# A layer norm's variances as 112 rows by 16 columns, an early root, and the first input load in two halves

### Which function is being tuned?

```python
def _layernorm(x, axis=-1, eps=1e-05):
    m = jnp.mean(x, axis=axis, keepdims=True)
    v = jnp.var(x, axis=axis, keepdims=True)
    return (x - m) / jnp.sqrt(v + eps)

x = x + linear_attention(_layernorm(x))             # norm 0
x = x + cross_attention(_layernorm(x), ctx_1024)    # norm 1, ctx (32, 1500, 128)
x = x + mixture_of_experts(_layernorm(x))           # norm 2
x = x + retention(_layernorm(x))                    # norm 3
x = x + cross_attention(_layernorm(x), ctx_1024)    # norm 4
x = x + feed_forward(_layernorm(x))                 # norm 5
```

### What does the change do?

The reciprocal roots are 112 partitions x 16 columns: each of the 16 tiles of 112 rows is loaded as the weights and multiplied by one column of 1/128. Spreading takes, for each tile, its column of roots broadcast over 128 columns as the weights and the identity as the moving side. A root of one element stands at the head of each norm on ScalarE. The matrix of 1/128 is loaded first, with a semaphore of its own, x in two halves after it; the wait for the other weights of the first layer comes later on TensorE and VectorE. Three of the four semaphore increments behind the sums of weighted values are gone.

```diff
+SUMS_AWAITED = ((1, 1),)
...
+        early = sb("early", 1, 1)
...
-        rstd = sq[:, :CW]
+        rstd = sb("rstd", UW, TILES)
...
-            sp.dma_start(x[:], d["xT"]).then_inc(S["x_in"], 16)
+            sp.dma_start(w["ones_mean"][:], d["ones_mean"]).then_inc(S["w_first"], 16)
+            for i in range(2):
+                half = slice(i * ROWS // 2, (i + 1) * ROWS // 2)
+                sp.dma_start(x[:, half], d["xT"][:, half]).then_inc(S[f"x_in{i}"], 16)
...
-                    r = mm(bank(4)[32 * c:32 * c + 32, :CW], w["ones_mean"][:, 0:32], sq[:, cs(c)], start=True, stop=True)
+                    for t in range(TPC * c, TPC * (c + 1)):
+                        r = mm(bank(4)[0:UW, t:t + 1], sq[:, t * UW:(t + 1) * UW], w["ones_mean"][:, 0:1], start=True, stop=True)
...
-                    mm(bank(5 + c % 2)[:, :CW], w["ident"][:, 32 * c:32 * c + 1].broadcast_to([UW, D]), rstd[0:UW, :],
-                       start=True, stop=True).then_inc(S["wide_ready"], 1)
+                    for i in range(TPC):
+                        t = TPC * c + i
+                        r = mm(bank(5 + c % 2)[:, i * UW:(i + 1) * UW], rstd[:, t:t + 1].broadcast_to([UW, D]), w["ident"][:],
+                               start=True, stop=True)
+                    r.then_inc(S["wide_ready"], 1)
...
-                    m.then_inc(S[f"sums_done{r}{half}"], 1)
+                    if (r, half) in SUMS_AWAITED:
+                        m.then_inc(S[f"sums_done{r}{half}"], 1)
...
-            weights(pe, "w_self0")
-            pe.wait_ge(S["x_in"], 16)
-            norm(0, lambda c: None)
+            pe.wait_ge(S["w_first"], 16)
+            norm(0, lambda c: pe.wait_ge(S[f"x_in{c // 2}"], 16), lambda: weights(pe, "w_self0"))
...
+                nc.scalar.activation(early[:], w["eps"][0:1, :], ACT.Sqrt)
...
-                nc.scalar.activation(rstd, bank(4)[:, :CW], ACT.Sqrt, bias=w["eps"][:]).then_inc(S["std_ready"], 1)
+                nc.scalar.activation(rstd[:], bank(4)[0:UW, 0:TILES], ACT.Sqrt, bias=w["eps"][0:UW, :]).then_inc(S["std_ready"], 1)
...
-                V.reciprocal(rstd, rstd).then_inc(S["rstd_ready"], 1)
+                V.reciprocal(rstd[:], rstd[:]).then_inc(S["rstd_ready"], 1)
...
+            norm(0)
             weights(dve, "w_self0")
-            dve.wait_ge(S["x_in"], 16)
-            norm(0)
             linear_attention()
```

More of the change, by code:

```diff
@@ L188, in build @@
         S = {n: sem(n) for n in (
-            "x_in", "w_self0", "w_cross0", "w_moe", "w_self1", "w_cross1", "w_ffn",
+            "x_in0", "x_in1", "w_first", "w_self0", "w_cross0", "w_moe", "w_self1", "w_cross1", "w_ffn",
             "mean_ready", "cen_ready", "sq_ready", "var_ready", "std_ready", "rstd_ready", "wide_ready", "xn_ready",
@@ L208, in build @@
             S.update({n: sem(n) for n in (f"{name}{i}" for i in range(count))})
-        S.update({n: sem(n) for n in ("sums_done00", "sums_done01", "sums_done10", "sums_done11")})
+        S.update({n: sem(n) for n in (f"sums_done{r}{half}" for r, half in SUMS_AWAITED)})
         weights_of = {
-            "w_self0": ["ones_mean", "eps", "ident", "a0_wq", "a0_wk", "a0_wv", "a0_wo", "a0_bo", "one", "headmask"],
+            "w_self0": ["eps", "ident", "a0_wq", "a0_wk", "a0_wv", "a0_wo", "a0_bo", "one", "headmask"],
             "w_cross0": ["c0_wq", "c0_bq", "c0_wk", "c0_bk", "c0_wv", "c0_bv", "c0_wo", "c0_bo",
```

### Where does the old version spend its time?

One profiled execution on the slowest core, in us unless ns is written; L12 is line 12 of the kernel. 1 busy time (PEld: TensorE's weight loads), 2 busy tenths in 40 slices (PEclk: granted clock), 3 DMA queues, 4 the chain that ended last, 5 costly groups with the idle time before them and its releaser, 6 DMA issues.

```text
span 1913.6 us, 59976 instructions
## 1 busy us (share of the span) xinstructions
PE 1767.7 (92%) x25472; PEld 1190.5 (62%) x25472; DVE 1306.6 (68%) x2281; ACT 1197.9 (63%) x1777; POOL 873.9 (46%) x360
## 2 busy tenths in 40 slices
PE   6968999999999999986898868999999999999988
PEld 4735666677666666763343536776666667766663
DVE  5765777777777777764233466777777777777752
ACT  2136777777777777761333236777777777777753
POOL 3155555566655556610000353665655556565500
PEclk8888999999999999997899979999999999999999
DMA  3044656555556665530000055555555655555510
GB/s 90 1 112 112 149 145 142 142 129 128 128 144 145 143 144 130 129 94 1 0 0 32 9 141 135 132 128 128 140 147 144 143 132 128 128 139 146 132 32 19
DMA packets 80214, 207.86 MB, mean 109 GB/s; under 512 B 17560, under 2 KB 20640, under 8 KB 79904
## 3 DMA queue, kind: packets, MB, share of 16 engines
q1 hardware_dynamic: 80160, 207.07, 44.6%
HBM read 54.51 MB, written 0.92 MB: 29 GB/s over the span
## 4 chain that ended last, share of the span: by engine, by line
PE 85%; DVE 7%; ACT 3%; issue 3%; DMA 1%; POOL 0%; SPq 0%; POOLq 0%; DVEq 0%; ACTq 0%; PEldq 0%
PE turned L483 18%; PE sums L497 17%; PE ring L477 13%; PE ring L451 9%; PE ring L457 7%; DVE bankmax L1045 4%; PE sums L682 3%; PE sums L489 3%; PE ring L503 2%; PE turned L694 2%; ACT pT L806 1%; DVE pT L970 1%; PE ring L385 1%; PE turned L396 1%; PE ring L694 1%
## 5 line engine op out<-in xcount | busy, mean ns | idle before, releaser
L1045 DVE TENSOR_REDUCE bankmax<-ring 128x2 f32<-128x1000 f32 x768 | 903.2, 1198 | 274.5 <-PE ring L477 274.2
L806 ACT ACTIVATE pT<-turned 128x1344 f32<-128x1344 f32 x512 | 660.7, 1291 | 235.3 <-PE turned L483 229.8
L483 PE MATMUL turned<-qstack,kstack 128*128 128x112 bf16 x6144 | 395.8, 215 | 13.2 <-ACT pT L806 12.7
L483 PEld LDWEIGHTS turned<-qstack,kstack 128*128 128x128 bf16 x6144 | 320.6, 99 | 101.0 <-issue 50.3
L497 PE MATMUL sums<-pT,v 128*32 128x112 f32 x12288 | 349.3, 262 | 4.5 <-ACT pT L806 2.8
L477 PE MATMUL ring<-kstack,qstack 64*64 64x500 bf16 x3072 | 301.1, 395 | 45.0 <-DVE bankmax L1045 28.0
L497 PEld LDWEIGHTS sums<-pT,v 128*32 128x32 f32 x12288 | 287.6, 110 | 52.6 <-issue 40.8
L1245 POOL TENSOR_TENSOR kroom<-kT,w_zero 128x1500 bf16<-128x1500 f32 x64 | 172.0, 2687 | 270.9 <-DMA kstack<-kroom 243.4
L1238 POOL TENSOR_TENSOR qstack<-qall,w_mask 128x896 bf16<-128x896 f32 (+1 forms) x64 | 107.6, 1681 | 316.2 <-PE turned L483 259.6
L812 ACT CAST qstack<-sums 2x224 bf16<-2x224 f32 (+1 forms) x512 | 171.5, 335 | 103.4 <-PE sums L489 100.4
L477 PEld LDWEIGHTS ring<-kstack,qstack 64*64 64x64 bf16 x3072 | 91.7, 103 | 220.2 <-issue 195.0
(11 more groups left out here) (210 smaller groups left out, 1390.3 us busy)
## 6 DMA issues: line engine op xcount, KB each, us to landing
kstack<-kroom SPq DMA_DIRECT2D x768, 187.5 KB, 5.2
ctx_room<-ctxT_dram SPq DMA_DIRECT2D x64, 750.0 KB, 5.4
qall<-cT SPq DMA_DIRECT2D x12, 336.0 KB, 6.1
kroom<-m_w_dram SPq DMA_DIRECT2D x1, 1024.0 KB
ctx_room<-m_w_dram SPq DMA_DIRECT2D x1, 1024.0 KB
x<-xT_dram SPq DMA_DIRECT2D x1, 896.0 KB, 4.6
outT_dram<-x SPq DMA_DIRECT2D x4, 224.0 KB, 1.9
kroom<-f_w_dram SPq DMA_DIRECT2D x2, 256.0 KB, 3.3
```

Source lines behind the costliest of these rows:

```text
L483: r = mm(turned_scores[0:KW, kt // TPC, kt % TPC * UW:(kt % TPC + 1) * UW], kstack[:, h, u, AT[kt]:AT[kt] + KW], qstack[h][:, u, :, :], st ...
L806: nc.scalar.activation(pT[:, u].rearrange("p t q -> p (t q)").rearrange("p (j c) -> p j c", j=KC), turned_scores[0:KW, :, :TPC * UW], ACT. ...
L1045: V.tensor_reduce(bankmax[:, at:at + 2, j], ring[:, banks, :KCW], AX.X, ALU.max).then_inc(S[f"max_done{i}{j}"], 1)
```

### How fast was the old version?

| what | value |
|---|---|
| device time, median of 3 | 1915.04 us |
| profiled execution: its time, its span | 1915.56 us, 1913.6 us |
| TensorE busy | 1767.7 us (92%) |
| chain that ended last: TensorE, VectorE, ScalarE, issue | 85%, 7%, 3%, 3% |
| norm 0: first mean matmul starts, last product starts | 7.71, 25.30 us |
| norm 1: last squares' sums start, spreading starts, last product starts | 98.61, 103.54, 107.08 us |
| norm 2: first squares' sums start, last product starts | 881.53, 892.86 us |
| chain: sums of weighted values, L497 | 17% |

### What did the forecast say?

It took each norm as a serial chain of TensorE, VectorE and ScalarE with nothing hiding the waits. Gains of 7.8 (norms 2, 3, 5) + 5.5 (norm 0) - 2 (norms 1, 4) = 11 us gave 1904; predicted 1905, range 1898 to 1912 us.

### Faster or slower?

About level: a run takes 0.46% more time than it did.

The kernel with the change took 1923.36 us (median of six runs, 1915.0 to 1930.0) against 1914.09 us before (six runs, 1912.12 to 1916.69): ratio 1.0046, 95% interval 1.0028 to 1.0064. It is 0.46% slower, some 9 us.

A forecast was written before the change was run, and what follows sets the result against it.

The forecast's parts named there:

- The reciprocal, the root and its table load: In norm 2: reciprocal from 2.95 to about 0.15 us, root from 0.64 to about 0.25 us, table load leaves the chain.
- The sums: In norm 2: 32 instructions with new weights each, at the experts' gate's 0.11 us each, 3.5 us for 2.33 us.
- The spreading of norms 2, 3 and 5: After each norm's reciprocal: 32 instructions at the value projection's pace, 4.6 us against 5.0 us before, partly at clock 0.50.
- The prediction's own way to slower: One-column matmuls leave TensorE at clock 0.50, spreading 0.29 us each; six norms lose some 3 us each, 1926 us; slower: 0.07.
- Norms 1 and 4: First keys already fill the reciprocal's time and spreading ran at full clock: about 1 us lost in each, 2 together.
- Norm 0: First norm: starts 1.4 us earlier, is not paced by the means, has a shorter middle; gain of 5.5 us.
- The loops over the elements: TensorE runs almost without gaps there; untouched but for three semaphore increments per element, for which nothing is counted.

### Why was the prediction wrong?

**The main cause of the outcome.** Behind the 32 one-column instructions of the sums TensorE stands at clock 0.50, and what follows at half pace takes back nearly all that the small root and reciprocal give: in norm 2 the spreading took 6.95 us at clock 0.51, where it takes 3.93 us at 1.00, and the six norms together took 89.50 us after the change and 90.75 before. With 112 columns moving in the sums in place of one, and nothing else changed, the changed kernel took 1904.80 us instead of 1923.36. With the new form alone (sums, root, reciprocal and spreading, without the new loads) the same edit turned 1925.76 into 1908.44 us and the six norms from 92.40 into 75.20. With that gain gone, a second and smaller cost comes on top, less firmly shown: TensorE runs out of instructions in the first cross-attention, which took 776.3 us after the change and 770.7 before. With 48 small matmuls added in idle time ahead of it, the kernel before went from 1915.93 to 1923.11 us (ratio 1.0022, interval 1.0002 to 1.0043). The new loads and the early root gave some 4 to 5 us back (ratio 0.9974, interval 0.9948 to 1.0000, with them and without the new form).

**The reciprocal, the root and its table load.** Forecast: 2.95 us down to 0.15, 0.64 to 0.25, the table load off the chain. Measured 0.25 and 0.27 us, and even where the table load stayed behind the squares (the form alone) it ended before the sums did. Right, but for 0.1 us.

**The sums.** Forecast 3.5 us from the pace of the experts' gate, 0.11 us an instruction; measured 3.21 us at clock 1.00 in norm 2. Right in size, and the step that did the harm, since the forecast looked at how long they take and not at what they leave behind.

**The spreading of norms 2, 3 and 5: the step that failed.** It was put at 4.6 us on the value projection's pace, which is a pace at full clock, with the argument that TensorE would no longer idle through the reciprocal. In norm 2 TensorE idled 0.65 us, not 4.0, and yet the clock was 0.51 and the spreading took 6.95 us. At clock 1.00, with the 112-column sums, it takes 3.93 us. The three norms gave 0.60, 0.95 and 0.56 us instead of 2.6 each; with 112 columns they give 3.5 to 3.7. The prediction's own way to slower named this mechanism, at 0.29 us an instruction; it is 0.22 (6.95 us for 32). Its 1926 us does not come out of its terms, as six norms that lose 3 us each on 1915 us make 1933; that it lies near the measured time is luck. A warning stood beside the row that priced the sums: the gate's matmuls of 8 columns ran at clock 0.88 in the window of their first 22 and at 0.50 in the next, without any idle time between:

```profile
896.00:898.20 2.20, 2.15 (x12) 2.05 (x11) 0.00 (x0) 0.00 (x0) 0.00 (x0) 0.50 0.00 0
```

**Norms 1 and 4.** Forecast a loss of 1 us each, for the longer sums and spreading. Norm 1 lost 1.2 us, near the forecast by luck: its first keys ran at clock 0.50 (93.5 to 96.8 us), and with 112-column sums it gains 0.4 us. Norm 4 lost 2.9 us (4.6 with the form alone). Its first keys ran at 0.54, and 1.7 of the 2.9 us go with 112-column sums. The other 1.2 us stay: its means, which stand ahead of its sums, ran at 0.59 after the change and at 0.60 with 112-column sums (4.1 us; before, at 1.00, 2.5). With the form alone and 112 columns they ran at 1.00. Why is not shown.

**Norm 0.** Forecast 5.5 us; its last product ends at 19.61 us, not 25.92, so 6.3 us. Right in size.

**The loops over the elements.** The prediction counted nothing there. The three dropped semaphore increments indeed do nothing (1922.55 us with them back, and elements of 22.25 and 22.45 to 22.50 us in the middle of the loops either way). But a longer instruction stream in the norms seems to reach the loops by another way: stops of 1.1 to 3.3 us inside like matmuls, 2.8 us in all in the trace after and 6.1 us in the longest execution traced (span 1929.0 us), where the one of 3.27 us was also followed by 3.4 us at half clock. With them the first cross-attention took 775.4 to 782.3 us, without them 770.7 to 771.6. This term was missing.

**What stays open.** Why a block of instructions arrives late with the longer code is not shown. Where the loop's code lies against the 16 KB blocks, how full the DMA engines are when a block is asked for, and the changed timing ahead of the loop are all possible, and no run tells them apart. The stops vary between executions, and each kernel was traced in one: the new form alone has the same longer code and no stop of over 0.5 us in its trace, which is of its quickest execution. The kernel before also has executions of 1920 to 1931 us (7 of 31 on one chip), none of them traced, so it may have such stops too. The 1.6 us that the retention lost are there with 112-column sums as well (32.05 us), but not with the form alone and 112 columns (30.44 us); their cause is open.

### What carries over to other kernels?

Before replacing a few wide matmuls by many narrow ones, ask what clock they leave for the work right behind them, and price that work at both levels. Where the weight load sets the pace anyway, let the moving side be wide: here 112 columns cost 3.31 us where one cost 3.21, and bought back 17 us. And look at TensorE's instruction stream as a possible cost: stops in the middle of like instructions, which the trace shows as "issue", came into a kernel that had none in its trace when 192 loads and matmuls were added ahead of a loop.

### What did the runs show of the hardware?

- TensorE can be busy 3.21 of 3.25 us and have its clock halved right after: behind 32 one-column matmuls with 112-column weights it fell from 1.00 to 0.51 in the spreading; behind 32 with 112 columns, busy 3.31 of 3.34 us, it stayed at 1.00. The Trainium skill, page "TensorE: Matmul & The Clock Gate", section "What's actually happening", has the clock set by how busy the array was of late and gives two states, 1.2 and 2.4 GHz. The two levels agree with the windows here; the busy time that the profile shows does not tell the two kernels apart.
- At full clock the spreading's 32 loads of 128 columns with 112 moving took 3.64 to 3.95 us, 0.11 to 0.12 us each; at 0.51 they took 0.22.
- TensorE stopped for up to 3.27 us in the middle of like matmuls and went on, in thirteen stops of thirteen, 1.43 to 1.69 us after the end of a 16,384-byte transfer of the instruction queue. In ten of them the data transfers filled all 16 DMA engines; in three none ran.
